# Keys and queries of a tile projected together, two banks each for expert tiles, and a third early expert phase

### What does this kernel compute?

```python
q = softmax((x @ Wq.T + bq) @ Wfq.T + bfq)      # over all 256 features
k = softmax((x @ Wk.T + bk) @ Wfk.T + bfk)
v = x @ Wv.T + bv
scores = einsum('bhsd,bhtd->bhst', q, k)        # 16 heads of 16
probs = scores / sum(scores, axis=-1)
x = layernorm(x + einsum('bhst,bhtd->bhsd', probs, v))
idx = argmax(einsum('bsd,td->bst', x, sign(tile_sigs)))   # one of 8 experts
x = layernorm(x + (x @ W[idx] + b[idx]))
# x: 4 x 1024 x 256, float32
```

### What does the change do?

Keys and queries of a tile have one slot and one projection: both weight matrices lie side by side, and each matmul has 512 columns in place of 256, into one whole bank. The second fold comes ahead of the loop, and its weights are loaded earlier. The query exponentials are transposed three slots after the projection and kept in a ring of 11 tiles until the batch's matrix is there. The ring of split inputs shrinks from 11 to 4 tiles. Expert tiles of the early phases alternate between two banks for products and two for transposes, where they had one each. A third early phase takes 4 tiles after 28 token tiles, so that 19 remain after the last. Steps of the expert tiles lag one slot more, and the order within a slot of VectorE and ScalarE differs.

```diff
-def key_slot(t):
-    return t if t <= BATCH else 2 * t - BATCH
-def query_slot(t):
-    return 2 * t + BATCH + 1
+def front_slot(t):
+    return 2 * t
 def pair_slot(p):
-    return query_slot(2 * p + 1)
+    return 4 * p + 20
+def ctx_slot(t):
+    return pair_slot(t // 2) + (1 if t % 2 == 0 else 3)
 def kv_slot(b):
-    return key_slot(BATCH * b + BATCH - 1) + 4
+    return front_slot(BATCH * b + BATCH - 1) + 5
...
-CUTS = [16, 24, 32]
-ROW_TILES = [8, 8, 23]
-EARLY = PHASE_FIRST[-1]
-EARLY_SLOT = 64
-LATE_SLOT = 98
-SLOTS = 136
+CUTS = [16, 24, 28, 32]
+ROW_TILES = [8, 8, 4, 19]
+EARLY_SLOT = 72
+PACED = 12
+SLOTS = 150
 def c_slot(n):
-    return EARLY_SLOT + 2 * n if n < EARLY else LATE_SLOT + n - EARLY
+    return EARLY_SLOT + 2 * n if n < PACED else EARLY_SLOT + 2 * PACED + n - PACED
...
+NORM_SLOTS = []
+for _n in range(EXPERT_TILES):
+    _slot = c_slot(group_of(_n)[-1]) + 6 + (_n % GROUP) * (2 if _n < PACED - GROUP else 1)
+    NORM_SLOTS.append(max([_slot] + [other + 1 for other in NORM_SLOTS[-1:]]))
 def norm_slot(n):
-    return c_slot(n) + (11 if n < EARLY else 8)
+    return NORM_SLOTS[n]
...
-    XT_RING, X_RING, E_RING, Y_RING, XS_RING = 11, 16, 4, 8, 8
+    XT_RING, X_RING, E_RING, ET_RING, Y_RING, XS_RING = 4, 16, 4, 11, 8, 8
...
-        F_BANKS, XST_BANKS = (0, 1, 3), (7, 2, 4)
         def f_bank(n):
-            return F_BANKS[0] if n < EARLY else F_BANKS[n % 3]
+            return n % 2 if n < PHASE_FIRST[-1] else (0, 1, 3)[n % 3]
         def xsT_bank(n):
-            return XST_BANKS[0] if n < EARLY else XST_BANKS[n % 3]
+            return (2, 7)[n % 2] if n < PHASE_FIRST[-1] else (2, 7, 4)[n % 3]
...
-            def project(i, kind, t):
+            def project(t, part):
+                pe.wait_ge(xTs_ready, t + 1)
+                if t >= 2:
+                    pe.wait_ge(neg_ready, 2 * (t - 2) + 2)
                 for xi, wi in ((0, 0), (0, 1), (1, 0)):
                     for c in range(2):
-                        last = pe.matmul(proj_ps[FRONTS[i][0] % 2], xTs[:, t % XT_RING, xi, c, :],
-                                         weights[:, wi, c, :], start=(xi + wi + c == 0), stop=((xi, c) == (1, 1)))
+                        last = pe.matmul(proj_ps[t % 2][:, part, :], xTs[:, t % XT_RING, xi, c, :],
+                                         wkq[:, wi, c, part, :], start=(xi + wi + c == 0), stop=((xi, c) == (1, 1)))
...
             fold(0, wk_loaded)
             pe.wait_ge(fold_saved, 1)
+            project(0, 0)
+            pe.wait_ge(fold_saved, 2)
+            fold(1, wq_loaded)
+            pe.wait_ge(fold_saved, 4)
+            pe.wait_ge(neg_ready, 1)
+            project(0, 1)
             for S in range(SLOTS):
-                if S in FRONT_AT:
-                    project(*FRONT_AT[S])
+                for t in fronts.get(S, ()):
+                    if t:
+                        project(t, slice(0, 2))
                 for t in gs.get(S, ()):
                     key_products(t)
-                for t in queries.get(S - 2, ()):
+                for t in fronts.get(S - 3, ()):
                     query_transposes(t)
-                for t in queries.get(S - 3, ()):
+                for t in ctxs.get(S, ()):
                     contexts(t)
...
-                if S == 3:
-                    fold(1, wq_loaded)
```

More of the change, by code:

```diff
@@ L18 @@
 CHUNK = 4
-def key_slot(t):
-    return t if t <= BATCH else 2 * t - BATCH
-def query_slot(t):
-    return 2 * t + BATCH + 1
+NT = 32
+def front_slot(t):
+    return 2 * t
 def pair_slot(p):
-    return query_slot(2 * p + 1)
[L37 to L42, removed]
+    return 4 * p + 20
+def ctx_slot(t):
+    return pair_slot(t // 2) + (1 if t % 2 == 0 else 3)
 def kv_slot(b):
-    return key_slot(BATCH * b + BATCH - 1) + 4
+    return front_slot(BATCH * b + BATCH - 1) + 5
 def g_slot(t):
     b = t // BATCH
-    return max(key_slot(t) + 2, kv_slot(b - 1) + 2 if b else 0)
+    return max(front_slot(t) + 3, kv_slot(b - 1) + 2 if b else 0)
 GROUP_SIZES = [8, 4, 4, 4, 4, 4, 4]
@@ L60, in group_slot, with group_of, ends_group, group_cols @@
     return pair_slot((GROUP_FIRST[g] + GROUP_SIZES[g]) // 2 - 1)
-CUTS = [16, 24, 32]
-ROW_TILES = [8, 8, 23]
-PHASE_FIRST = [0, 8, 16]
-EXPERT_TILES = 39
-CUT_GROUP = [GROUP_FIRST.index(c) - 1 if c < NT else len(GROUP_SIZES) - 1 for c in CUTS]
-EARLY = PHASE_FIRST[-1]
-EARLY_SLOT = 64
-LATE_SLOT = 98
-SLOTS = 136
-def c_slot(n):
-    return EARLY_SLOT + 2 * n if n < EARLY else LATE_SLOT + n - EARLY
+CUTS = [16, 24, 28, 32]
+ROW_TILES = [8, 8, 4, 19]
+PHASE_FIRST = [sum(ROW_TILES[:k]) for k in range(len(CUTS))]
+WORD = 8
+WORD_FIRST = [sum(-(-c // WORD) for c in ROW_TILES[:k]) for k in range(len(CUTS) + 1)]
+EXPERT_TILES = 39
+GROUP = 4
+CUT_GROUP = [max(g for g in range(len(GROUP_SIZES)) if GROUP_FIRST[g] < c) for c in CUTS]
+EARLY_SLOT = 72
+PACED = 12
+SLOTS = 150
+def c_slot(n):
+    return EARLY_SLOT + 2 * n if n < PACED else EARLY_SLOT + 2 * PACED + n - PACED
+def group_of(n):
+    return range(n - n % GROUP, min(n - n % GROUP + GROUP, EXPERT_TILES))
+def ends_group(n):
+    return n == group_of(n)[-1]
+def group_cols(n):
+    return slice(group_of(n)[0], group_of(n)[-1] + 1)
+NORM_SLOTS = []
+for _n in range(EXPERT_TILES):
+    _slot = c_slot(group_of(_n)[-1]) + 6 + (_n % GROUP) * (2 if _n < PACED - GROUP else 1)
+    NORM_SLOTS.append(max([_slot] + [other + 1 for other in NORM_SLOTS[-1:]]))
 def norm_slot(n):
-    return c_slot(n) + (11 if n < EARLY else 8)
+    return NORM_SLOTS[n]
 def at(slot_of, count, lag=0):
@@ L104, in build @@
     FILL = X * REGION
-    WORD = 8
-    WORDS = -(-EXPERT_TILES // WORD)
+    WORDS = WORD_FIRST[-1]
     MOST = 24
     PAIRS = NT // 2
-    XT_RING, X_RING, E_RING, Y_RING, XS_RING = 11, 16, 4, 8, 8
-    GROUP = 4
+    XT_RING, X_RING, E_RING, ET_RING, Y_RING, XS_RING = 4, 16, 4, 11, 8, 8
     rows = nc.dram_tensor("routed_rows", (FILL + P, ROW), F32, kind="Internal").ap()
@@ L129, in build @@
         bias_sb = sb("bias_sb", [P, X * E])
-        wkc = sb("wkc", [P, 2, 2, E], F32R)
-        wqc = sb("wqc", [P, 2, 2, E], F32R)
+        wkq = sb("wkq", [P, 2, 2, 2, E], F32R)
         wvT_sb = sb("wvT_sb", [P, 2, E])
@@ L157, in build @@
         filler = sb("filler", [P, ROW])
-        neg_s = sb("neg_s", [P, 3, E])
-        neg_max = sb("neg_max", [P, 3])
+        neg_s = sb("neg_s", [P, 3, 2, E])
+        neg_max = sb("neg_max", [P, 3, 2])
         ek = sb("ek", [P, 2, E])
@@ L173, in build @@
         eq = sb("eq", [P, E_RING, E])
-        eT_sb = sb("eT_sb", [P, E_RING, 2, P])
+        eT_sb = sb("eT_sb", [P, ET_RING, 2, P])
         rden = sb("rden", [P, 2, 2, 2, HH])
@@ L209, in build @@
         packed_f = sb("packed_f", [P, MOST // WORD])
-        row_tab = sb("row_tab", [P, WORDS * WORD], I32)
+        row_tab = sb("row_tab", [P, EXPERT_TILES + WORD], I32)
         expert_tab = sb("expert_tab", [P, WORDS], I32)
@@ L233, in build @@
         fold_ps, fold_row_ps = bank[2][:, :], bank[6][:, 0:E]
-        proj_ps = [bank[0][:, 0:E], bank[1][:, 0:E]]
+        proj_ps = [bank[i][:, :].rearrange("p (k e) -> p k e", k=2) for i in range(2)]
         eT_ps = bank[2][:, 0:E].rearrange("p (c t) -> p c t", c=2)
@@ L318, in expert_phase, with starts_word, projected @@
             return max(k for k, first_n in enumerate(PHASE_FIRST) if first_n <= n)
[L320 to L327, removed]
+        def starts_word(n):
+            return (n - PHASE_FIRST[expert_phase(n)]) % WORD == 0
         def load_experts(engine, n):
-            engine.wait_ge(expert_tab_ready, expert_phase(n) + 1)
-            return engine.value_load(expert_tab[0:1, n // WORD:n // WORD + 1], min_val=0, max_val=X ** WORD - 1)
+            k = expert_phase(n)
+            engine.wait_ge(expert_tab_ready, k + 1)
+            w = WORD_FIRST[k] + (n - PHASE_FIRST[k]) // WORD
+            return engine.value_load(expert_tab[0:1, w:w + 1], min_val=0, max_val=X ** WORD - 1)
         def expert_columns(word, n):
[L336 to L346, removed]
+            bits, i = X.bit_length() - 1, (n - PHASE_FIRST[expert_phase(n)]) % WORD
+            return bass.ds(((word >> (bits * i)) & (X - 1)) * E, E)
+        def projected(t):
+            return t + 2 if t else 1
+        splits = at(front_slot, NT, -2)
+        fronts, ctxs = at(front_slot, NT), at(ctx_slot, NT)
         pairs = at(pair_slot, PAIRS)
@@ L380, in _ @@
             load_xT(0)
+            sp.dma_start(w_raw[:, 2], halves(Wq)).then_inc(wq_loaded, 16)
+            sp.dma_start(w_raw[:, 3], halves(WfqT)).then_inc(wq_loaded, 16)
             load_x(0)
@@ L383, in _ @@
             load_x(1)
[L384 to L387, removed]
             sp.dma_start(sigs[:, :, :], halves(sigsT)).then_inc(sigs_loaded, 16)
@@ L505, in _ @@
             for S in range(SLOTS):
-                for t in keys.get(S - 2, ()):
+                for t in fronts.get(S - 3, ()):
                     sum_keys(t)
-                if S in (33, 35):
```

(112 more changed lines are left out.)

### Where does the old version spend its time?

How to read it: one execution, slowest core, us unless ns; L and a number is a source line. 1 busy time by engine, 2 the same in 40 slices (tenths; PEclk the granted TensorE clock), 3 DMA queues, 4 the chain that set the end, 5 groups by cost and what they waited for, 6 DMA issues and landing times.

```text
span 252.3 us, 4878 instructions
## 1 busy us (share of the span) xinstructions
PE 200.9 (80%) x1253; PEld 172.6 (68%) x1253; DVE 158.6 (63%) x628; ACT 128.7 (51%) x353; POOL 100.6 (40%) x133
## 2 busy tenths in 40 slices
PE   5799889999997899999977888768775789997000
PEld 1579788889996898989867678647543468885000
DVE  0385875878779886987877747784436236778000
ACT  2043653575756557575755545564431435978500
POOL 5012511221115547554360602315674414677770
PEclk9589999999999999999999999995976559999655
DMA  4953682044040052141012600124325555751210
GB/s 126 369 168 129 211 289 86 4 160 178 0 166 0 3 188 90 44 147 45 0 66 72 188 23 24 66 61 156 127 84 196 168 149 151 200 175 69 95 59 0
DMA packets 21226, 28.57 MB, mean 113 GB/s; under 512 B 3117, under 2 KB 16942, under 8 KB 21072
## 3 DMA queue, kind: packets, MB, share of 16 engines
q1 hardware_dynamic: 17456, 19.47, 24.4%
q0 software_dynamic: 3456, 8.66, 9.4%
q10 hardware_dynamic: 288, 0.13, 0.3%
HBM read 18.52 MB, written 10.65 MB: 116 GB/s over the span
## 4 chain that ended last, share of the span: by engine, by line
PE 64%; DVE 13%; issue 8%; ACT 6%; DMA 3%; POOL 3%; DVEq 1%; POOLq 0%; SPq 0%; ACTq 0%
PE bank L1110 13%; PE bank L983 12%; PE bank L999 11%; PE pair_banks L1033 6%; PE bank L1058 5%; ACT ekn L533 3%; PE bank L1097 3%; PE bank L1043 3%; DMA w_raw<-in_WfkT 3%; POOL out L500 3%; PE pair_banks L1110 2%; PE bank L1023 2%; PE bank L957 2%; DVE yc L861 2%; PE bank L1010 2%
## 5 line engine op out<-in xcount | busy, mean ns | idle before, releaser
L500 POOL DMA_INDIRECT out<-o_sb,xs_id x39 | 37.9, 971 | 37.7 <-ACT o_sb L593 31.3
L1110 PE MATMUL bank<-w_sb,xsT 128*128 x124 | 40.2, 456 | 6.5 <-DVE yc L861 5.0
L491 POOL DMA_INDIRECT routed_rows<-x,row_of x32 | 32.6, 1019 | 26.4 <-DVE row_of L772 18.3
L484 POOL TENSOR_TENSOR esum<-esum,ekn 128x256 f32<-128x256 f32 x24 | 18.3, 761 | 53.8 <-ACT ekn L533 53.8
L999 PE MATMUL bank<-ekn,x_sb 128*128 128x256 f32 x128 | 34.2, 393 | 4.0 <-ACT ekn L533 4.0
L1110 PEld LDWEIGHTS bank<-w_sb,xsT 128*128 128x128 f32 x124 | 25.2, 225 | 12.8 <-issue 10.1
L983 PE MATMUL bank<-wkc,xTs 128*128 128x256 f32 x192 | 31.5, 301 | 2.5 <-DVE xTs L663 2.5
L861 DVE TENSOR_TENSOR yc<-bank,bias_sb 128x256 f32<-128x256 f32 x31 | 13.1, 423 | 28.6 <-PE bank L1110 27.6
L983 PE MATMUL bank<-wqc,xTs 128*128 128x256 f32 x192 | 31.0, 297 | 0.0
L526 ACT COPY eT_sb<-bank 128x256 f32<-128x256 f32 x32 | 11.9, 371 | 37.1 <-PE bank L1023 37.1
L562 ACT ACTIVATE ek<-neg_s,neg_max 128x256 f32<-128x256 f32 x32 | 16.1, 504 | 25.5 <-DVE neg_max L673 25.5
(11 more groups left out here) (128 smaller groups left out, 368.9 us busy)
## 6 DMA issues: line engine op xcount, KB each, us to landing
xs<-routed_rows SPq DMA_DIRECT2D x39, 132.0 KB, 2.4
xT_sb<-in_xT SPq DMA_DIRECT2D x8, 512.0 KB, 4.3
x_sb<-in_x SPq DMA_DIRECT2D x8, 512.0 KB, 3.9
w_sb<-in_W SPq DMA_DIRECT2D x2, 1024.0 KB, 9.3
routed_rows<-filler SPq DMA_DIRECT2D x8, 132.0 KB, 1.9
bias_sb<-in_b SPq DMA_DIRECT2D x1, 1024.0 KB, 5.6
out<-o_sb,xs_id POOLq DMA_INDIRECT x39, 2.4
routed_rows<-x,row_of POOLq DMA_INDIRECT x32, 2.5
```

Source lines behind the costliest of these rows:

```text
L484: pool.tensor_tensor(esum[:, b % 2, :], first_in, ekn[:, t % E_RING, :], ALU.add).then_inc(esum_ready, 1)
L491: pool.indirect_dma_start(out=rows, out_offset=bass.IndirectOffsetOnAxis(ap=row_of[:, t:t + 1], axis=0), in_=x1[:, t, :], in_offset=None, ...
L500: pool.indirect_dma_start(out=out, out_offset=bass.IndirectOffsetOnAxis(ap=xs_id[:, n:n + 1], axis=0), in_=o_sb[:, n % Y_RING, :], in_offs ...
L1110: last = pe.matmul(f_ps(n), xsT[:, n % 4, c, :], w_sb[:, c, expert_columns(word, n)], start=(c == 0), stop=(c == 1))
```

### What were the times without the change?

| | |
|---|---|
| Time, median of 3 | 252.04 us (251.54 to 252.17) |
| Profiled execution, its own time | 254.07 us |
| Its span | 252.3 us |
| TensorE matmul (PE) busy | 200.9 us (80%) |
| VectorE (DVE) busy | 158.6 us (63%) |
| ScalarE (ACT) busy | 128.7 us (51%) |
| GpSimd (POOL) busy | 100.6 us (40%) |

### What happened to the run time?

The edit saved 6.8% of the run time.

The changed kernel takes 236.89 us (median of four runs, 233.59 to 239.32), against 251.87 us before (251.54 to 252.17): a ratio of 0.9323, with a 95% interval of 0.9237 to 0.9409. The profiled execution is the one of 233.59 us; its span is 231.9 us, 20.4 us under that of before.

What follows compares the result with a forecast made beforehand. The prediction took TensorE to bound the kernel through the attention loop and GpSimd's output scatters, one every 1.27 us, at the end. Its terms, -3 + 2 - 5 - 2 = -8 us, gave 244 us, range 237 to 251.

Steps and rivals of the forecast that it cites:

- the one on the attention loop: Attention loop: TensorE bounds it, busy 93% of 60 to 100 us; the loop should end a little earlier at most.
- The term for joining the projections: Projections: two turns of 0.71 us each become one joined turn of 1.32 us; over 32 tiles, -3 us.
- The second fold ahead of the loop: Ahead of the loop: the fold, 1.73 us amid other work before, cannot overlap there; +2 us.
- The four scatters that leave the end: End of the kernel: the third early phase takes four tiles from the last 23; 4 x 1.27 = -5 us.
- The term for the second banks: Last count to late phase: with two banks eight tiles fit about where four stood; late phase starts earlier, -2 us.
- the way to a slower end that the prediction named: Before the late phase: tiles keep 3.23 us each, delaying it 13 us against 5 saved; near 258 us, held unlikely.

### Why was the prediction wrong?

The direction was right and the size was not: 244 us was forecast, with 237 to 251 as the range, and the changed kernel took 236.89 us, just under the range, 15.0 us less than before where 8 had been counted.

The main cause of the outcome is two gains that lie in different places. Keys and queries in common slots, with ScalarE's new order and the new lags, are worth about 7 us, where the prediction had 1: with the second banks and the third early phase taken out again, the kernel took 245.13 us, against 252.55 us before. Two banks and a third early phase together are worth 11.2 us more, where it had 7: 233.97 us for the whole change on the same chip.

1. The step that failed first was the one on the attention loop: it named TensorE as the bound, busy 93% of 60 to 100 us, and let the loop "end a little earlier at most". So the new order on ScalarE and the new slots were put at nothing. Behind the 93% was a ring. ScalarE copied the transposed queries ahead of scaling the keys, so the scaling waited for TensorE's transposes, and TensorE's next key products waited for the scaling: 15 waits, 3.3 us in all, and in each of these turns a weight load that no longer overlapped, so that a turn of key products took 1.13 us in place of 0.86. It is shown by a run of the kernel before in which only these two steps on ScalarE were exchanged: 245.35 us against 252.68 us, with the 15 waits gone. The change scales ahead of the copy and has the copy one slot later; the 15 waits are gone there too. The prediction gave -1 us to all that lies ahead of the last count (the count after all 32 token tiles); the profiles have -11.5 us. They have 3.3 us more up to the first key product, 9.8 us less (7.7 in a second profile of the changed kernel) from there to the last context product (of a query tile with its batch's matrix), and 5.0 us less from there to the last count. The removed ring accounts for 7.2 us of the middle part in the run with the exchange alone; that it does so in the changed kernel too is an inference, as the ring was not put back there. The last part is no work of the ring, since the exchange alone leaves it at 21.1 us, against 21.2 before. It is 15.1 us with the second banks and the third early phase taken out, and TensorE's granted clock in it is 1.00 in place of 0.83; which of the new slots and lags brings this stays open. That the exchange alone and the change without banks and third phase came to the same time (0.972 and 0.9718 of the time before) is a coincidence by these profiles: they gain in different places.

2. The term for joining the projections, -3 us, was of the right order in the loop, and what joining is worth in all is open. The joined turn takes 1.38 to 1.49 us, where 1.32 was estimated, and two turns of 256 columns in the same place 1.43 to 1.53 us; that is 1.6 us over 32 tiles. With the projections unjoined the kernel took 240.87 us, 5 to 6.5 us more than the change by the ratios to the kernel before. Of this the stretch from the first to the last key products shows 1.1 to 2.6 us; the rest lies ahead of it and behind the last count.

3. The second fold ahead of the loop was counted as a cost of 2 us. In the profile of the changed kernel TensorE stands still there for 0.98 us, until VectorE has saved the folded weights and bias, and the first key products start at 20.0 us where they started at 16.7 (17.5 us in a second profile). So it is a cost, but its size is not clear: the kernel before with the exchange on ScalarE has its first key products at 15.1 us, though TensorE's list is the same up to there.

4. The four scatters that leave the end were sized well or somewhat too small, 5.1 us: the part from the first product of the late phase to the end became 5.6 us shorter, and without the third early phase the changed kernel took 241.24 us, 0.956 of the time before against 0.9254 and 0.9323 for the whole change, thus 6 to 8 us.

5. The term for the second banks, -2 us for an earlier late phase (the tiles that follow the last table), was about right: its first product came 3.3 us nearer to the last count, with nine tiles between them where six stood. What the term hides shows when the banks are taken away: with one bank each and three early phases the kernel took 250.77 us, the tiles stood 3.2 us apart, and the first product of the late phase came 29.7 us after the last count in place of 17.8. This is the way to a slower end that the prediction named (its own terms add up to 259 us, and not 258), and it kept the right side of it: the third phase with one bank is worse than none (0.9867 against 0.9718 of the time before, some 4 us). Two banks without the third phase gain 4 us (0.956 against 0.9718), and both together 11 to 12. So they pay in full only together: the banks empty the gap ahead of the late phase, and the third phase fills it with tiles that would otherwise lengthen the end.

6. A sum of stages missed what ties them. At the end, GpSimd's scatters are a queue of fixed speed, one every 1.275 us. The change starts that queue 6.7 us earlier and cuts its waiting from 18.5 to 4.7 us, which together is about the 20.4 us by which the profiled execution became shorter.

### What carries over to other kernels?

A busy share of 93% does not say that an engine sets its own pace: look for a wait that returns once per tile, follow it back, and where it ends in an engine that works through a list in order, see whether an entry ahead of it waits for the first engine. Here such a ring was undone by exchanging two entries. Two changes that come to the same time need not gain in the same place: cut the profiles at the same events before calling one the cause of the other. Take parts of a change out singly and together before giving each a worth: here one part made the kernel slower without the other, and faster with it. And where the end is a queue of fixed speed, count its entries and its waiting, since work that is moved ahead pays as much as it fills waiting there.

### What was not expected of the hardware?

TensorE's granted clock between the last count and the late phase differs much between the change and the change with one bank each, which multiply the same nine tiles there. The stretch of the kernel before, up to the first product of the late phase; of the change, up to two tiles ahead of it; and of the change with one bank each, up to one tile ahead of it (length, busy of PE, PEld, DVE, ACT and POOL, granted clock, DMA, GB/s):

```profile
184.80:205.90 21.10, 14.53 (x41) 9.87 (x41) 8.83 (x36) 5.89 (x16) 10.29 (x11) 0.58 0.52 169
```

```profile
173.20:188.80 15.60, 10.92 (x49) 8.21 (x47) 10.36 (x44) 6.47 (x20) 11.07 (x12) 0.89 0.67 218
```

```profile
175.80:203.20 27.40, 18.55 (x54) 12.15 (x52) 10.53 (x44) 8.39 (x23) 10.80 (x11) 0.64 0.49 156
```

Means of 0.58 and 0.64 are mostly the lower of the two levels, 1.2 GHz, and 0.89 is mostly 2.4 GHz. With one bank each, a product of four matmuls took 2.07 us in most of the stretch; with two, 2.07, 1.53 and then 1.03 us from tile to tile. So the single bank cost twice here: by the wait between two tiles, and by the lower clock that came with it.

The change also made a new, smaller ring. In its first ten tiles, before any contexts run, the chain goes from the split of the inputs on VectorE to the projection and back:

```profile
27.15 0.44 DVE xTs L672
27.63 1.69 PE bank L990 x6
30.36 0.44 DVE xTs L672
30.84 1.67 PE bank L990 x6
```

A tile takes 3.2 us there, though TensorE's own work for it is 2.8 us (1.67 for the projection, 0.86 for the key products, 0.22 for the transposes). Over some eight tiles that is about 3.6 us (an estimate: 8 x 0.45). Which part of the change sets it, the smaller ring of split inputs or the place of the split behind the two maxima, was not tried.
